# A graph network of four layers on one core: the order of offset loads, weighing and range checks in the first layer

**Profiler page.** How to read it: one execution, slowest core, us unless ns; L and a number is a source line. 1 busy time by engine, 2 the same in 40 slices (tenths; PEclk the granted TensorE clock), 3 DMA queues, 4 the chain that set the end, 5 groups by cost and what they waited for, 6 DMA issues and landing times.

```text
span 3908.6 us, 57070 instructions
## 1 busy us (share of the span) xinstructions
PE 2958.1 (76%) x18427; PEld 2099.9 (54%) x18492; DVE 1929.7 (49%) x6665; ACT 1249.6 (32%) x3431; POOL 2404.2 (62%) x2178
## 2 busy tenths in 40 slices
PE   1989887787677727669966997859996665499974
PEld 1766665556565615534434554546665554355553
DVE  6888877766565426442233222532244445222268
ACT  1555667676566715500013000420011113000025
POOL 2777777767555544257755776037777773577772
PEclk9999989899998958779985999979998887699987
DMA  6677677788667747558853775255644444777764
GB/s 244 82 139 130 102 143 146 143 177 164 140 128 163 144 90 227 154 159 239 238 143 95 200 197 156 87 172 180 189 143 143 136 145 140 253 227 227 223 192 145
DMA packets 485738, 639.76 MB, mean 164 GB/s; under 512 B 79146, under 2 KB 427524, under 8 KB 480708
## 3 DMA queue, kind: packets, MB, share of 16 engines
q0 software_dynamic: 153600, 258.41, 33.3%
q1 hardware_dynamic: 307130, 365.42, 29.3%
q10 hardware_dynamic: 24714, 12.28, 1.1%
HBM read 427.79 MB, written 208.12 MB: 163 GB/s over the span
## 4 chain that ended last, share of the span: by engine, by line
PE 31%; POOL 24%; issue 15%; DVE 12%; DMA 8%; ACT 7%; DVEq 2%; SPq 0%; ACTq 0%; POOLq 0%
POOL rows_buf L778 21%; PE PSA L807 9%; PE PSA L824 5%; PE PSA L584 4%; PE PSA L1147 2%; DVE accT L1281 2%; DMA T<-S 2%; DMA A<-rows_buf,big 2%; PE PSA L1244 2%; PE PSA L1235 2%; ACT accT L1302 2%; POOL A L1414 2%; PE PSA L1131 1%; DVE big L1217 1%; DMA rows_buf<-T,idx 1%
## 5 line engine op out<-in xcount | busy, mean ns | idle before, releaser
L1414 POOL DMA_INDIRECT A<-rows_buf,big x572 | 900.7, 1575 | 423.5 <-ACT rows_buf L1157 157.8
L778 POOL DMA_INDIRECT rows_buf<-T,idx x888 | 848.2, 955 | 315.8 <-issue 264.8
L824 PE MATMUL PSA<-S,rows_buf 128*128 128x128 bf16 (+2 forms) x5904 | 583.9, 260 | 249.3 <-DMA rows_buf<-X,idx 134.6
L824 PEld LDWEIGHTS PSA<-S,rows_buf 128*128 128x128 bf16 (+2 forms) x5904 | 548.3, 149 | 328.2 <-issue 208.9
L876 DVE TENSOR_TENSOR accT<-PSA,accT 128x256 f32 (+2 forms) x354 | 132.8, 375 | 1096.4 <-PE PSA L824 1087.4
L778 POOL DMA_INDIRECT rows_buf<-X,idx x528 | 511.1, 968 | 173.8 <-issue 157.2
L1235 PE MATMUL PSA<-big 128*128 128x392 bf16 (+5 forms) x731 | 200.7, 356 | 217.9 <-DVE accT L1281 164.2
L1147 PE MATMUL PSA<-XRS,rows_buf 128*128 128x256 f32 x1144 | 314.5, 399 | 0.0
L1281 DVE TENSOR_TENSOR accT<-PSA,accT 128x392 f32 (+4 forms) x283 | 225.6, 797 | 160.8 <-issue 63.5
L729 ACT ACTIVATE accT<-accT,vec 128x500 f32<-128x500 f32 (+3 forms) x26 | 17.7, 693 | 717.3 <-DVE accT L727 717.3
L807 PE MATMUL PSA<-XRS,rows_buf 128*64 128x512 bf16 (+3 forms) x912 | 244.6, 383 | 0.0
(11 more groups left out here) (287 smaller groups left out, 5588.0 us busy)
## 6 DMA issues: line engine op xcount, KB each, us to landing
XRS<-Ad SPq DMA_DIRECT2D x144, 512.0 KB
Ad<-accT SPq DMA_DIRECT2D x28, 1568.0 KB, 6.6
rows_buf<-Ad SPq DMA_DIRECT2D x72, 512.0 KB
XRS<-in_xpad SPq DMA_DIRECT2D x192, 128.0 KB, 3.1
rows_buf<-A SPq DMA_DIRECT2D x48, 512.0 KB, 4.1
A<-accT SPq DMA_DIRECT2D x3, 6272.0 KB
Awd<-accT SPq DMA_DIRECT2D x6, 3136.0 KB, 9.8
XRS<-X SPq DMA_DIRECT2D x144, 128.0 KB, 2.9
```

What stands on the lines that cost most here:

```text
L778: s_hg[i % RING].on(pool.indirect_dma_start(Gv(i % RING, j), None, table, bass.IndirectOffsetOnAxis(idx[:, c:c + 1], 0)), 16)
L824: last = pe.matmul(PS[i % 2][0:F, W * h:W * h + W], Gv(i % RING, j)[:, o:o + F], hits[:, i % SRING, j, :], start=j + part == 0, stop=j == ...
L1414: pool.indirect_dma_start(A, bass.IndirectOffsetOnAxis(tgt[:, c:c + 1], 0), G[:, i % RING, j, :], None, compute_op=ALU.add).then_inc(s_k[n ...
```

**Starting point.**

| what | us |
|---|---|
| median of three runs | 3915.18 (3912.34 to 3918.17) |
| profiled execution's own time | 3909.88 |
| its span | 3908.6 |
| PE / DVE / ACT / POOL busy | 2958.1 / 1929.7 / 1249.6 / 2404.2 |
| granted TensorE clock, mean of the span | 0.889 |
| scatters of the first layer (POOL, x572) | 900.7 busy |

**Task.**

```python
msgs = edge_val[:, None] * x[edge_col]                 # edge_col = dst (sorted), edge_val = edge_weight
agg = segment_sum(msgs, edge_row, num_segments=6250)   # edge_row = src
x = layernorm(x + agg @ W.T)
```

**Patch.** Three things are changed, all for the first layer's loop. The offsets of VectorE's additions are loaded into registers in sets of up to eight units ("pieces"), two sets are kept, and the next set is loaded at the middle unit of the present one, where before a set was loaded at its own first unit. ScalarE's `weigh(i + 1)` is issued behind `messages_out(i - 1)`. The four quarters of a late window's check stand in four steps, one in each, where before they stood two in a step; and `place_units` counts the units of the late windows (those past the second after the last hot one) at 1.3 times their cost.

```diff
+PIECES = []
+for w in ORDER:
+    of = [u for u in UNITS if u.w == w]
+    PIECES += [of[i:i + 8] for i in range(0, len(of), 8)]
+for i, piece in enumerate(PIECES):
+    for u in piece:
+        u.piece = i
...
 def cleared_at(w, i):
 
-    return FINAL[w].step + 3 + i // 2
+    return FINAL[w].step + 3 + (i if TURN[w] > LASTHOT else i // 2)
...
-    cost = lambda u: 1.2 + 0.7 * u.k if u.hot else 0.2 + 0.051 * u.n + u.k * (0.35 + 0.0128 * u.n)
+    cost = lambda u: 1.2 + 0.7 * u.k if u.hot else (1.3 if TURN[u.w] > LASTHOT + 2 else 1.0) * (0.2 + 0.051 * u.n + u.k * (0.35 + 0.0128 * u.n))
...
+        def places(k):
+
+            piece = PIECES[k]
+            spread.places[k % 2] = nc.values_load_multi_w_load_instructions(
+                offs[:, piece[0].number:piece[-1].number + 1], engines=[ET.DVE], min_val=0, max_val=W - piece[0].n,
+                skip_runtime_bounds_check_because="held under W - n")[1]
+
         def unit_out(u):
 
-            q = u.at - FIRST[u.w].at
-            if q % 8 == 0:
-                spread.offs = nc.values_load_multi_w_load_instructions(
-                    offs[:, u.number:min(u.number + 8, FINAL[u.w].number + 1)], engines=[ET.DVE], min_val=0, max_val=W - u.n,
-                    skip_runtime_bounds_check_because="held under W - n")[1]
-            slots = lambda ap: ap.rearrange("p (b s) -> p b s", s=W)[:, :, bass.ds(spread.offs[q % 8], u.n)]
+            piece = PIECES[u.piece]
+            if u.at == 0:
+                spread.places = [None, None]
+                places(0)
+            if u is piece[len(piece) // 2] and u.piece + 1 < len(PIECES):
+                places(u.piece + 1)
+            to = spread.places[u.piece % 2][u.at - piece[0].at]
+            slots = lambda ap: ap.rearrange("p (b s) -> p b s", s=W)[:, :, bass.ds(to, u.n)]
...
-            if i + 1 < NCOLD:
-                weigh(i + 1)
             for u in us[1:2]:
                 build_unit(u)
                 unit_copy(u)
...
                 messages_out(i - 1)
+            if i + 1 < NCOLD:
+                weigh(i + 1)
             for u in us[3:]:
                 build_unit(u)
                 unit_copy(u)
```

**Outcome.** New time over old: 1.002, so close to no change.

The changed kernel takes 3922.71 us (median of 37 runs, 3908.82 to 3935.99) against 3913.48 us for the kernel before (37 runs, 3903.52 to 3924.2). The ratio is 1.002 with a 95% interval of 1.0012 to 1.0029: slower by 0.2%, some 9 us. The profiled execution has a span of 3919.7 us, 11.1 us more than before, at a mean clock of 0.892 against 0.889. The last scatter of the first layer starts at 1404.1 us, and before it did at 1397.2 us; so most of the difference arises in the loop that was changed. (Numbers of lines in the kernel after: the adding line L1281 is L1297 now; L1235 is L1242, L1255 is L1262, L1131 is L1138, L1110 is L1117, L1147 is L1154, L1157 is L1164, L1302 is L1318, L1414 is L1430.)

The account below looks back on a forecast made before the run. Late in the first message pass no engine is full, so the step was taken as a chain of waits. Gains of 25, 3 and 4 us sum to 32 us off 3915.18 us: 3883 us, range 3856 to 3914 us.

Parts of the forecast that it names:

- the early loading of offsets: VectorE's additions at a window's first unit, late first-layer loop: earlier loads hide 25 of 52.6 us of issue waits.
- the weighing's new place: ScalarE in the first layer's loop: 1.6 us of weighing moves behind copies that VectorE and GpSimd await, gaining 3 us.
- the new plan of steps: First layer's loop: weight 1.3 moves work from 10.7 to 8.2 us steps, quarter checks spread ScalarE's work; net gain 4 us.
- The rival in the prediction: First layer's loop: offset loads stall anywhere, some 96 early steps grow 0.3 us each; near 3930 us; chance of slower 0.19.

**Why the prediction was wrong.**

**What was measured, and its main cause.** The prediction added up three gains, 25 us from the early loading of offsets, 3 us from the weighing's new place and 4 us from the new plan of steps, to 3883 us; the changed kernel took 3922.7 us. The change has one part that gains 45 us and two that lose it again, and the larger of these is the weighing behind the message copies. The kernel before with that move alone took 3951.4 us against 3915.4 us; the changed kernel with that move alone undone took 3875.8 us against 3922.7 us. It costs 36 us alone and 47 us in the change, and it turns a kernel 1.1% faster into one 0.2% slower.

**The step that failed: the weighing, counted as a gain of 3 us.** The prediction saw that ScalarE mostly waits for TensorE at the message copies, and took this as a reason that the order there matters little. It is the reason that it matters. Work placed ahead of that wait is done inside it, for nothing; placed behind it, it starts when TensorE has delivered the last products, and then delays the next things that others need: the routes of the next step on TensorE, and the row sums that VectorE takes from ScalarE. With the move alone TensorE's waits for weighed tiles rose from 11.7 us in 6 places to 53.1 us in 59, VectorE's for the row sums from 11.2 to 56.6 us, and the last scatter of the loop came 41.8 us later. The prediction named the need ("must be done before the next step's routes") but priced it at next to nothing. With the weighing behind the unit copies but ahead of the message copies the kernel took 3886.2 us, 25 us under its kernel before, and of ScalarE's waits for the messages' products 151.5 us were left, where there had been 199.1 us; so the first half of the move was right, and worth more than was counted for the whole.

**The offsets: right mechanism, size off.** The prediction counted 25 of the 52.6 us in which VectorE stood before additions for nothing shown. With the early loads alone the stalls fell by 31.1 us, to 21.5 us, TensorE's waits for the adder by 31.9 us, the last scatter came 38.5 us earlier, and the median 45 us. The stalls stood where TensorE waited for the adder, so nearly all of them counted. What makes the rest of the 45 us wasn't isolated; the granted clock, 0.94 against 0.92 from 900 to 1350 us, may have a part in it. The Trainium skill, "Runtime: NRT & Kernel Launch", section "Instruction fetch mechanics", gives about 200 ns for each register loaded from HBM; for eight that would be 1.6 us, an estimate from that page. The offsets here lie in on-chip memory, and the stalls at sets of eight were 4.5 us on average when the values were used at once and 1.6 us with the early loads.

**The plan: wrong sign.** The prediction counted a net gain of 4 us, since units would move from steps of 10.7 us to steps of 8.2 us. With the plan alone the first 80 steps took 719.0 us in place of 672.5 us, 9.0 us each in place of 8.4 us, and the last 63 took 606.8 us in place of 628.8 us, 9.6 us each in place of 10.0 us: plus 46.5 us early, minus 22.0 us late, and 23 us in the median. Steps changed as was forecast, early ones longer and late ones shorter; the sizes were wrong. Worked out from `place_units`, 200 of the 366 units stand in the first 80 steps, where before it were 179. So 21 more units cost 2.2 us each there, and gave back 1.0 us each behind, an estimate that puts all of the difference on the units (the dense blocks, other work of the same loop, also start eight steps sooner). The prediction compared the mean lengths of the steps, 8.2 and 10.7 us; but a unit that left a long step of waits gave back only half of what it cost in a step where TensorE was 89% busy. With the early loads in, the plan costs 6 us, which is within the spread of the runs.

**The rival in the prediction.** It said that the offset loads stall wherever they stand and that early steps grow by 0.3 us. Its first half is wrong: the loads did hide. Its second half is what the plan did, and more: with the plan alone 80 early steps grew by 0.6 us each, and the late ones gave back half of that. But the plan's loss was all but gone once the loads stood early (6 us), and what took the gain away again was the weighing, which this rival doesn't have. So that the end near 3930 us lies close to the 3922.7 us that came is in part luck.

**What to carry to other kernels.**

In an engine that works in order, a piece of work that another engine will want soon belongs ahead of the wait that the engine makes anyway, not behind it: the same 1.6 us of weighing, in 143 steps, made this kernel 25 us faster just ahead of the message copies and 36 us slower just behind them. (The early loads together with the weighing just ahead of the copies weren't run.) Loads of registers belong well ahead of their use, at a place where nobody waits for the engine. Before moving work from long steps to short ones, ask what one unit costs in a busy step and what it gives back in a step of waits, not how long the steps are. And measure the parts of a bundled change one by one, since here a gain of 1.2% was hidden behind two losses.

**What the runs showed of the hardware that wasn't expected.**

Register loads on VectorE cost most where their value is used at once: 18 stalls of 2.9 us on average (up to 7.2 us) shrank to 18 of 1.2 us (up to 2.3 us) when loads of the same size stood some units ahead of their use. Matched to the units by counting the additions, the long ones of the kernel before are the eleven at the first unit of a window, where a set of eight is loaded, 4.5 us on average; the seven at sets of four took 0.3 to 0.6 us. With the early loads, ten stalls at sets of eight took 1.6 us on average and six at sets of four 0.2 to 0.8 us. A window's first unit waits for a check of ScalarE too, but with that wait in place and only the load moved, only two stalls were left at first units (0.2 and 2.3 us). Waits of up to 12.3 us before an addition, listed as "issue" in the kernel after, aren't such stalls: the one of 11.8 us that ends at 660.32 us ends 0.2 us after a window's check has stored its last sum (659.93 to 660.13 us), for which that addition waits, and the kernel before lists five of this kind, 48.1 us in all, under ScalarE's check. The label "issue" can hide a real wait.
